# Which image rows share a ring slot: two blocks of four rows 64 rows apart, or eight consecutive rows

**Trace summary.** How to read it: one execution, slowest core, us unless ns; L and a number is a source line. 1 busy time by engine, 2 the same in 40 slices (tenths; PEclk the granted TensorE clock), 3 DMA queues, 4 the chain that set the end, 5 groups by cost and what they waited for, 6 DMA issues and landing times.

```text
span 256.4 us, 2287 instructions; the slowest of 8 cores (250.2 to 256.4 us)
## 1 busy us (share of the span) xinstructions
PE 199.4 (78%) x744; PEld 88.6 (35%) x744; DVE 213.1 (83%) x277; ACT 127.0 (50%) x171; POOL 61.6 (24%) x46
## 2 busy tenths in 40 slices
PE   0086765676459698878859788989989999999991
PEld 0053332343324243223213233444434444444440
DVE  6374567776636879999999999988989999999992
ACT  2000000000001138667656658856998888888873
POOL 0000000000000508977758698230210000000000
PEclk9999599979959869999997979999999999999998
DMA  6986999999992396669999989622776677676688
GB/s 137 273 275 167 303 303 331 318 336 340 285 341 98 119 343 257 248 189 295 291 360 267 367 277 368 247 113 93 263 293 273 259 286 283 241 295 273 245 319 311
DMA packets 20040, 68.46 MB, mean 267 GB/s; under 512 B 1883, under 2 KB 2779, under 8 KB 20028
## 3 DMA queue, kind: packets, MB, share of 16 engines
q1 hardware_dynamic: 20028, 68.31, 77.1%
HBM read 33.96 MB, written 33.55 MB: 263 GB/s over the span
## 4 chain that ended last, share of the span: by engine, by line
PE 32%; DMA 29%; DVE 21%; SPq 8%; ACT 3%; issue 3%; POOL 2%; POOLq 0%; ACTq 0%; DVEq 0%
PE ps_w L744 24%; DMA ring<-x 24%; DVE ring L597 9%; DVE bn L508 8%; DMA out<-ring 4%; PE ps_s L732 3%; PE ps_f L687 3%; DVE dcomp L581 3%; SPq L275 2%; ACT ring L453 1%; SPq L319 1%; DMA stacked<-gates 1%; POOL pair_sum L374 1%; SPq L318 1%; POOL pair_sum L377 1%
## 5 line engine op out<-in xcount | busy, mean ns | idle before, releaser
L744 PE MATMUL ps_w<-dcomp,wout 128*128 128x512 f32 x256 | 125.5, 615 | 5.4 <-DVE ring L597 4.7
L508 DVE BATCH_NORM_STATS2 bn<-ring 128x6 f32<-128x512 f32 x128 | 81.1, 688 | 23.3 <-DMA ring<-x 23.3
L453 ACT ACTIVATE ring<-ring,mean 128x1024 f32<-128x1024 f32 x63 | 72.1, 1148 | 30.5 <-DVE ring L597 30.5
L597 DVE SCALAR_TENSOR_TENSOR ring<-ring,mean,ps_w 128x1024 f32<-128x1024 f32 x63 | 80.1, 1273 | 3.1 <-PE ps_w L744 3.0
L744 PEld LDWEIGHTS ps_w<-dcomp,wout 128*128 128x128 f32 x256 | 49.1, 196 | 58.2 <-issue 54.8
L687 PE MATMUL ps_w<-ring,con 128*64 128x256 f32 x256 | 37.5, 451 | 29.7 <-DMA ring<-x 16.2
L581 DVE SCALAR_TENSOR_TENSOR dcomp<-dcomp,con 128x512 f32<-128x512 f32 x49 | 43.7, 896 | 1.2 <-ACT dcomp L436 1.2
L436 ACT ACTIVATE dcomp<-ps_s 128x512 f32<-128x512 f32 x64 | 37.1, 583 | 6.3 <-PE ps_s L732 6.3
L687 PEld LDWEIGHTS ps_w<-ring,con 128*64 128x64 f32 x256 | 20.6, 162 | 46.1 <-DMA ring<-x 20.5
L410 ACT ACTIVATE square<-bn 128x128 bf16<-128x128 f32 x2 | 0.7, 371 | 66.3 <-DVE bn L508 66.3
L374 POOL TENSOR_TENSOR pair_sum<-ring 128x1024 f32<-128x1024 f32 x11 | 25.9, 2352 | 19.5 <-DMA ring<-x 19.5
(11 more groups left out here) (50 smaller groups left out, 55.2 us busy)
## 6 DMA issues: line engine op xcount, KB each, us to landing
ring<-x SPq DMA_DIRECT2D x30, 1024.0 KB, 12.4
out<-ring SPq DMA_DIRECT2D x29, 1024.0 KB, 4.3
out<-ring SPq DMA_DIRECT2D x5, 512.0 KB, 3.2
ring<-x SPq DMA_DIRECT2D x4, 512.0 KB, 10.7
stacked<-zin SPq DMA_DIRECT2D x4, 128.0 KB, 3.1
out<-ring SPq DMA_DIRECT2D x2, 256.0 KB, 3.2
stacked<-gates SPq DMA_DIRECT2D x2, 128.0 KB, 3.1
sel<-selectors SPq DMA_DIRECT2D x1, 194.0 KB
```

The lines of the kernel that those rows point to most:

```text
L453: nc.scalar.activation(xs, xs, ACT.Identity, bias=mean[:, b, 0:1]).then_inc(out_ready, 1)
L508: last = nc.vector.bn_stats(bn[:, row:row + 2].rearrange("p r m -> p (r m)"), ring[:, slot(b, i), k, 2 * j:2 * j + 2].rearrange("p r f -> ...
L597: nc.vector.scalar_tensor_tensor(out=xs, in0=xs, scalar=mean[:, b, 0:1], in1=ps_w[:, n], op0=ALU.subtract, op1=ALU.mult).then_inc(scaled, 1)
L744: last = nc.tensor.matmul(ps_w[:, n, k], wout[:, b, k].rearrange("p c h -> p (c h)"), dcomp[:, q % DEPTH, :], start=True, stop=True)
```

**Old kernel.**

- median of 3 runs: 261.49 us (261.02 to 263.24)
- span of the profiled execution, slowest core (core 3): 256.4 us
- spans of the 8 cores: 250.2 to 256.4 us
- granted clock, median of die 0 / die 1: 0.976 / 0.953
- VectorE busy: 213.1 us (83%)
- TensorE busy: 199.4 us (78%)
- ScalarE / GpSimd busy: 127.0 us (50%) / 61.6 us (24%)
- DMA: 20,040 packets, 68.46 MB, mean 267 GB/s
- loads of 1 MB: 30, median 12.4 us from issue to landing
- stores of 1 MB: 29, median 4.3 us from issue to landing

**Task.**

```python
# x: (16, 64, 256, 256) float32; G = 32 groups, so two channels in a group
def _gn(v): ...                      # (v - mean) / sqrt(var + eps) per batch and group

def _se_branch(z, w1, b1, w2, b2):   # 64 -> 16 -> 64, relu, sigmoid
    ...

def _L0_conv_ref(g, ...):            # g = _gn(x)
    zt = _se_branch(jnp.mean(g, axis=2), w1, b1, w2, b2)      # mean over rows T
    zf = _se_branch(jnp.mean(g, axis=3), w1, b1, w2, b2)      # mean over columns F
    out = zf[:, :, :, None] * zt[:, :, None, :]
    out = jnp.einsum('bctf,oc->botf', out, wf) + bf           # one plane s[t, f]
    dcomp = jnp.where(out > THRESHOLDS, out, 0.0)             # 23 thresholds
    out = jnp.einsum('bktf,ck->bctf', dcomp, wf2) + bf2       # a gain for each element
    return out * g

x = x + _L0_conv_ref(_gn(x), ...)
```

**Modification.** In both views the order of the row index changes. Before, row `128 h + 64 k + 4 i + r` lay in slot `i`, block `k`, place `r`: two runs of four rows (4 KB each) for each partition, 64 rows apart. After, it is row `128 h + 8 i + 4 k + r`: eight consecutive rows, one run of 8 KB. The slots, the number of transfers and their bytes, all instructions of the engines and their order stay. The transfers that name a single block `k` (the two of a batch's last slot) still have 4 KB for each partition, and the stores by pieces still have runs of 2 KB.

```diff
-        x_v = x.rearrange("b c (h k i r) f -> b (c h) k i (r f)", h=HALVES, k=BLOCKS, i=CH)
-        out_v = out.rearrange("b c (h k i r) f -> b (c h) k i (r f)", h=HALVES, k=BLOCKS, i=CH)
+        x_v = x.rearrange("b c (h i k r) f -> b (c h) k i (r f)", h=HALVES, k=BLOCKS, i=CH)
+        out_v = out.rearrange("b c (h i k r) f -> b (c h) k i (r f)", h=HALVES, k=BLOCKS, i=CH)
```

**After the run.** The kernel now needs 1.2% less time.

The changed kernel took 256.88 us (256.54 to 257.48, 4 runs) beside 261.25 us (260.32 to 263.24, 4 runs) for the kernel before: a ratio of 0.9883, 95% interval 0.9839 to 0.9927. That is faster by 1.2%, or 3.1 us of 261.25 (1.9 to 4.2 us by the interval). Some executions are disturbed (one die at a lower granted clock, or the whole over 1.5% above the shortest), and while medians and ranges here take in all executions, ratios, their intervals and mean spans take the others alone, so that two medians need not divide to the ratio (here 0.983), and the profiles of disturbed executions are marked * in the tables.

The account below looks back on a forecast made before the run. DMA transfers were taken to bound the kernel at 25 to 65 and 130 to 152 us, TensorE from 186 us; 2.0 us of loads plus 0.5 us of the middle off 261.5 gave 259.0 us, range 253.5 to 264.5 us.

Parts of the forecast that it names:

- the sum: Whole kernel: 2.0 us from 52 us of chain loads plus 0.5 us of the middle, taken off 261.5 us.
- Where it acts: Only where transfers set the pace: 25 to 65 us (chain loads 21.33 to 73.39 us) and 130 to 152 us.
- the late stretch: From 186 us on, TensorE busy 59.33 of 60 us, DMA share 0.69: the change moves nothing there.
- The size in the load stretch: Loads on the chain, 21.33 to 73.39 us: 4% of transfer time back, 2.0 of 52 us.
- The reason for it: 4 KB take 204 ns in load stretch, 165 ns late; most of the difference is shared memory, unmended by longer runs.
- The issue of the loads: Loads' issue on SyncE at the start: the prediction gave it no term.
- From the load stretch to the end: From the loads to the kernel's end: the 2.0 us saved on chain loads was taken whole off the kernel's time.
- The middle: 130 to 152 us, a store of 9.92 us and load of 9.56 us on the chain: 0.5 us back.
- The faster outcome, 254.5 us: Both transfer stretches: half the packet-time difference is a per-row cost, 5 and 2 us back; faster by over 1%: 0.4.
- The way to the slower side: Same 72 us of transfers: 8 KB rows collide more, 4% or 2.9 us added, 264.4 us; slower by over 1%: 0.2.

**Why the prediction was right, and which step of it missed.**

The time: 259.0 us was forecast, a gain of 2.5 us of 261.5, and 256.88 us was measured beside 261.25. The medians lie 4.4 us apart; by the ratio, 0.9883 (0.9839 to 0.9927), the gain is 3.1 us (1.9 to 4.2). In a second comparison the changed kernel had 0.9901 (0.9857 to 0.9945). The direction and the range held, and the forecast gain lies within the interval; but the reason given for it was wrong, and the sum lacks a gain at the start and counts one in the middle that wasn't seen, so that the agreement of the size is partly luck. Point by point:

- **The main cause.** The gain is made by the loads of batch 0. With only those loads taking eight consecutive rows, and all other transfers as before, the kernel took 257.42 us beside 260.68, ratio 0.9882 (0.9835 to 0.9929), as much as the whole change (0.9883). With only batch 1's loads changed it was 0.9973 (0.9919 to 1.0028), with only the stores 1.0015 (0.9953 to 1.0076). What matters is where the rows lie, not that a packet grows: with the two blocks of a slot 8 KB apart instead of 64 KB, and every packet 4 KB as before, the kernel took 257.97 us beside 260.68, ratio 0.9894 (0.9851 to 0.9937). By which way the place acts is shown for one of two: the loads' packets wait less between 25 and 55 us. The other is below, under the issue.
- **Where it acts: right, but for the start.** The prediction said that the change can only act where transfers set the pace, mainly between 21 and 73 us, and not at all in the late stretch, where TensorE is busy for 59 of 60 us. The statistics of batch 0 close at 62.3 us instead of 65.2 on the mean of the cores, and in the late stretch packets got 3% cheaper (317.6 ns for 8 KB beside twice 164.1 for 4 KB), while the kernel with only its stores changed was no faster.
- **The size in the load stretch: right.** 4% of the transfer time was expected back. The rate went from 316.5 to 328.3 GB/s on the mean of the cores between 25 and 55 us, 3.7%.
- **The reason for it: the step that missed.** The prediction held that what can be won is the start and the jump of a row, and that the wait on memory shared by eight cores isn't mended by longer runs. It is the other way round. A packet of 4 KB that meets no wait takes 159 ns and one of 8 KB 309 ns, so a packet's fixed part is 2 x 159 - 309 = 9 ns, and the saving for 4 KB is half of that, 4.5 ns. The mean packet of 4 KB took 205.9 ns in the load stretch, thus 46.9 ns of waiting. In a kernel that takes the changed rows but holds them in the ring so that each packet is 4 KB, the mean was 198.5 ns, 39.5 ns of waiting; with packets of 8 KB 197.9 ns for each 4 KB, of which 154.5 need no wait and 43.4 are waiting. So the better addresses took 7 ns off the waiting, and the 4.5 ns that longer packets save were waited for instead: the rate is 329.1 GB/s with packets of 4 KB and 328.3 with 8 KB. These are one profile each. The end time of the kernel with packets of 4 KB, 0.994 (0.9863 to 1.0016), agrees with the changed kernel's 0.9901 (0.9857 to 0.9945) but isn't fine enough to exclude a part for the length.
- **The issue of the loads: put at nothing.** The sum starts at 21 us, on the chain, and has no term for the loads' start. SyncE issues a load of changed rows in 328 ns instead of 540 (median of the fifth to fifteenth load), and in the first 25 us a core moves 247 GB/s instead of 235: of the 2 us by which the loads are ahead at 55 us, 0.9 us are there at 25 us. The issues are cheaper in every kernel that gained, also with the blocks 8 or 32 KB apart (368 ns), and in neither of the two that didn't (540 ns for the loads of batch 0). No run parts the price of the issue from the packets' waiting, so how much of the 3.1 us each makes is open. A cheap issue alone isn't enough for a lead at 25 us: the kernel with neighbouring rows in packets of 4 KB (368 ns) moved 236 GB/s up to there, and in one of two profiles with the blocks 8 KB apart the rates before and after 25 us, 233 and 315.8 GB/s, are those of before.
- **From the load stretch to the end.** The prediction set the gain of the transfers equal to the gain at the end. In the mean of the cores less of it arrives in the profiles: closing the statistics gained 2.9 us, but the relu between the gate matmuls only 1.0 us (77.0 to 76.0). TensorE takes the sums of batch 1's slot 0 first, and the relu follows their start by 4.5 to 5 us; that start, which waits for the slot's load, moved from 72.4 to 71.2 us on the mean of the cores, and from 75.9 to 72.6 us on the latest. The metric is the slowest core, and there more was won: the latest relu was at 80.4 us before, and at 77.2 to 78.4 us in every profile with batch 0's loads on neighbouring rows. Over many executions it is the same: the mean span over the cores fell by 1.6 us (255.9 to 254.3) and the slowest core's by 2.8 us (259.3 to 256.5), ten of the changed kernel and thirteen of the one before. So the slowest core gained more than the mean one; that the latest relu is the way to it is read from one profile of the kernel before, of an execution 2 us shorter than any of the four timed beside the changed kernel, and not from an experiment.
- **The middle: not seen.** 0.5 us was expected between 130 and 152 us. The store and the load on the chain took 20.2 us beside 19.5, and batch 1's loads and the stores alone gave 0.9973 and 1.0015. Half a microsecond is 0.2%, less than these intervals resolve.
- **The faster outcome, 254.5 us: too large by its own numbers.** It took half of 204 - 165 ns as a cost of each row and gave all of it back, 5 and 2 us. With half as many rows only half of that cost comes back, some 2.5 and 1 us, which makes 258 us. Measured, the fixed part of a packet is 9 ns and not 20.
- **The way to the slower side: not seen.** Rows of 8 KB were to bind an engine for longer and collide more. The waiting for each 4 KB fell, from 46.9 to 43.4 ns.

The Trainium skill ("DMA: Bandwidth & Descriptors", Latency and other measured facts) reports that DMA copies of 128 partitions run slower where the pitch of a partition in memory is a large power of two, measured from 512 KiB to 8 MiB, and gives memory channels that coincide as an unproven inference. The pitch of a partition here is 128 KB in all kernels, and what differs is the distance of two blocks inside it; that 64 KB costs and 8 or 32 KB does not (0.9894 and 0.9891) could be of the same kind, but the traces here show the waiting, not the channel. The Trainium skill ("HBM Reference", Specifications (TRN2)) also gives each core about 358 GB/s when both cores of a pair stream. The 316 to 329 GB/s of this load stretch lie below that; no run here had a core alone.

What stays open: with the blocks 8 KB apart the time fell as much as with the change (0.9893 and 0.9894 in two comparisons, the second 0.9851 to 0.9937), though they share no run of 8 KB. Of its two profiles one, of the longest of its four executions, had the load stretch of before (206.2 ns for a packet, latest relu at 82.4 us), the other lay between that and the changed kernel (201.5 ns, 78.7 us). The long waits tell the two apart: of the 4 KB packets between 25 and 55 us 5.0% took over 511 ns in the kernel before and 2.8% with neighbouring rows, but 5.4% and 4.8% at 8 KB and 5.2% at 32 KB. So neighbouring rows do something in the load stretch that nearness alone doesn't, yet it isn't right that only they help the kernel's time, and it isn't shown by which stage the 8 KB kernel gains; its cheaper issues, 368 ns instead of 540, are one candidate that no run tested. The likely reading, that the distance of 64 KB between two blocks of the same transfer is what costs the time, by the waits or by the issue, is argued from the times, not shown.

**What to carry to other kernels.**

Where loads alone set the pace with all cores running, a view that changes only which rows a transfer takes can be worth a per cent, and where the pieces of one transfer lie 64 KB apart another distance is worth trying, even where each piece is already 4 KB long. Ask separately what a longer packet saves and what a better place saves: the first is read from the packets that meet no wait, the second from the mean, and only a kernel with the same addresses and short packets tells them apart. Look also at what the issuing engine pays for a transfer, as a view can change that too, and it counts where the queues are still filling. And judge an early stage by its latest core over all profiles, not by the chain of the one core shown.

**What the hardware showed that was not expected.**

- Packets of 8 KB cost nearly twice those of 4 KB: 309 beside 159 ns where a packet meets no wait, 317.6 beside 164.1 ns with stores alone. Three per cent is what the length itself gives there, and in the load stretch it gave nothing (329.1 beside 328.3 GB/s).
- SyncE's issue of a 1 MB store fell from 534 ns to 332 ns with runs of 8 KB, but to 372 ns also with 256 packets of 4 KB, on neighbouring rows or with the blocks 8 or 32 KB apart; the number of packets doesn't set it.
- The waiting in the load stretch is uneven: 14% of the 4 KB packets of the kernel before took over 1.5 times 159 ns and 5% over 511 ns, while 79% of them took exactly 159 ns. With the same packets on neighbouring rows 2.8% took over 511 ns.
